# Loading the first kept group in whole rows, four channels at a time, in a two-pass whitening and gating kernel

### What does this kernel compute?

```python
m = jnp.mean(x, axis=(0, 2, 3), keepdims=True)
xn = x - m
T = jnp.transpose(xn, (1, 0, 2, 3)).reshape(G, gs, -1)       # 16 groups of 16 channels
f_cov = jnp.einsum('gin,gjn->gij', T, T) / N
L = jnp.linalg.cholesky((1.0 - EPS) * f_cov + EPS * eye)
Linv = jsl.solve_triangular(L, jnp.broadcast_to(eye, (G, gs, gs)), lower=True)
x = einsum('gij,gjn->gin', Linv, T)                          # back to B, C, H, W

y = jnp.mean(x, axis=(2, 3))
y = relu6(jnp.einsum('rc,bc->br', w_guide, y))
y = jnp.einsum('cr,br->bc', w_fuse, y)
y = relu6((y - bn_mean) * lax.rsqrt(bn_var + 1e-5) * bn_gamma + bn_beta)
return x + y[:, :, None, None]
```

### What does the change do?

Kept group 0 is one part instead of two. Its 16 transfers carry four channels of whole rows (784 pixels) instead of eight channels of half rows. ACT splits it with 16 activations of a whole row instead of 32 of half a row, DVE with 4 subtractions instead of 8, and PE's 196 matmuls wait for all of its `lo`. `kept_summed` therefore counts four parts instead of five, and the loads of tiles 0 to 3 all wait for the whole of group 0. The addition of the two halves' sums goes.

```diff
-    ENDS = [[0, JB // 2, JB], [0, 98, 156, JB]]
-    QUANTA = [[2, 2], [2, 1, 1]]
+    ENDS = [[0, JB], [0, 98, 156, JB]]
+    QUANTA = [[4], [2, 1, 1]]
...
-            def split_kept(g, e):
+            def split_kept(g, e, first=0, end=GS):
 
                 k0, k1 = ENDS[g][e], ENDS[g][e + 1]
-                for c in range(0, GS, LO_C):
+                for c in range(first, end, LO_C):
...
             last = len(ENDS[1]) - 2
-            split_kept(0, 0)
+            split_kept(0, 0, 0, 8)
             dve.wait_ge(cov_ready, G - 1)
             take_last_moments(GH - 2, 0)
-            split_kept(0, 1)
+            split_kept(0, 0, 8, 16)
             dve.wait_ge(cov_ready, G)
             take_last_moments(GH - 2, 1)
             split_kept(1, 0)
-            step(nc.vector.tensor_tensor(accumulated(0, 0), accumulated(0, 0), accumulated(0, 1), ALU.add))
-            dve.sem_inc(first_sums_ready, 1)
             dve.wait_ge(kept_summed, part_index(1, 0))
             take_last_moments(GH - 1, 0)
...
                         pe.wait_ge(fuse_ready, 1)
-                        pe.wait_ge(first_sums_ready, 1)
```

More of the change, by code:

```diff
@@ L244, in whiten_and_gate @@
         kept_summed = sem("kept_summed")
-        first_sums_ready = sem("first_sums_ready")
         last_sums_ready = sem("last_sums_ready")
```

### What did one profiled run look like?

One profiled execution on the slowest core, in us unless ns is written; L12 is line 12 of the kernel. 1 busy time (PEld: TensorE's weight loads), 2 busy tenths in 40 slices (PEclk: granted clock), 3 DMA queues, 4 the chain that ended last, 5 costly groups with the idle time before them and its releaser, 6 DMA issues.

```text
span 724.8 us, 12388 instructions
## 1 busy us (share of the span) xinstructions
PE 586.9 (81%) x4721; PEld 430.2 (59%) x4721; DVE 422.2 (58%) x506; ACT 382.8 (53%) x852; POOL 0.7 (0%) x6
## 2 busy tenths in 40 slices
PE   0487678978768989999999999999989899897300
PEld 0486678878768979555666566656555555554100
DVE  5888989898989986444444444444444444343100
ACT  5888889898798960344444444444333333333100
POOL 0000000000000000000000000000000000000000
PEclk9998987989899999999999999999999999999755
DMA  9999999999999999699999999999999999999997
GB/s 337 410 407 408 410 410 410 410 410 409 410 410 390 373 405 390 235 419 428 429 429 430 430 428 428 429 428 431 429 430 426 430 429 430 429 430 427 427 408 297
DMA packets 64190, 296.00 MB, mean 408 GB/s; under 512 B 6360, under 2 KB 16672, under 8 KB 50208
## 3 DMA queue, kind: packets, MB, share of 16 engines
q1 hardware_dynamic: 55296, 205.54, 70.5%
q10 hardware_dynamic: 8864, 90.05, 29.3%
HBM read 192.81 MB, written 102.76 MB: 408 GB/s over the span
## 4 chain that ended last, share of the span: by engine, by line
PE 39%; DMA 25%; SPq 16%; issue 4%; DVE 4%; ACT 4%; ACTq 0%; DVEq 0%
PE ps L851 26%; DMA out_dram<-tiles 15%; SPq L341 12%; DMA tiles<-in_x_dram 7%; PE ps L789 6%; SPq L365 4%; DVE tiles L575 3%; PE ps L926 3%; DMA chunks<-in_x_dram 3%; ACT tiles L421 3%; PE ps L841 2%; PE ps L913 2%; ACT tiles L436 1%; ACT tiles L441 0%; DVE tiles L584 0%
## 5 line engine op out<-in xcount | busy, mean ns | idle before, releaser
L789 PE MATMUL ps<-tiles 128*128 128x128 f16 x3136 | 193.7, 228 | 62.5 <-DVE tiles L575 59.8
L789 PEld LDWEIGHTS ps<-tiles 128*128 128x128 f16 x3136 | 191.0, 103 | 65.7 <-issue 64.8
L575 DVE TENSOR_TENSOR tiles<-chunks,tiles 128x3136 f16<-128x3136 f32 x56 | 190.8, 3423 | 21.0 <-ACT tiles L421 20.8
L421 ACT ACTIVATE tiles<-chunks 128x784 f16<-128x784 f32 x224 | 188.9, 845 | 25.9 <-DMA chunks<-in_x_dram 12.2
L851 PE MATMUL ps<-tiles,weights 128*128 128x448 f32 x448 | 174.1, 540 | 0.0
L851 PE MATMUL ps<-tiles,small 128*128 128x448 f32 x336 | 134.3, 552 | 16.3 <-DMA tiles<-in_x_dram 16.3
L476 ACT ACTIVATE tiles<-ps,bias 128x448 f32<-128x448 f32 x112 | 70.9, 634 | 120.1 <-PE ps L851 110.8
L851 PEld LDWEIGHTS ps<-tiles,weights 128*128 128x128 f32 x448 | 82.7, 190 | 71.5 <-issue 70.8
L750 DVE TENSOR_SCALAR tiles<-ps,bias 128x448 f32<-128x448 f32 x112 | 76.6, 684 | 78.5 <-PE ps L851 78.5
L476 ACT ACTIVATE tiles<-ps,small 128x448 f32<-128x448 f32 x84 | 53.3, 634 | 109.6 <-PE ps L851 109.6
L851 PEld LDWEIGHTS ps<-tiles,small 128*128 128x128 f32 x336 | 62.4, 191 | 75.9 <-issue 54.6
(11 more groups left out here) (114 smaller groups left out, 90.5 us busy)
## 6 DMA issues: line engine op xcount, KB each, us to landing
chunks<-in_x_dram SPq DMA_DIRECT2D x248, 392.0 KB, 11.7
tiles<-in_x_dram SPq DMA_DIRECT2D x56, 1568.0 KB, 16.0
out_dram<-tiles ACTq DMA_DIRECT2D x53, 1568.0 KB, 30.8
out_dram<-chunks SPq DMA_DIRECT2D x8, 1568.0 KB, 26.1
out_dram<-tiles ACTq DMA_DIRECT2D x3, 896.0 KB, 7.5
out_dram<-tiles ACTq DMA_DIRECT2D x3, 672.0 KB, 7.2
chunks<-in_x_dram SPq DMA_DIRECT2D x4, 464.0 KB, 9.3
chunks<-in_x_dram SPq DMA_DIRECT2D x4, 320.0 KB, 6.5
```

What stands on the lines that cost most here:

```text
L421: nc.scalar.activation(hi[s][:, c], chunk_kw[:, slot, c % CH], ACT.Identity, accum_out=sums[:, bass.ds(i * (2 * GS) + (s * GS + c), 1)]).t ...
L575: nc.vector.tensor_tensor(lo[s][:, c:c + LO_C], chunk_kw[:, slot, u * LO_C:(u + 1) * LO_C], hi[s][:, c:c + LO_C], ALU.subtract).then_inc(l ...
L789: last = nc.tensor.matmul(cov[s], parts[:, s, k, :], parts[:, s, k, :], start=(k == 0), stop=(k == JB - 1))
```

### How fast was the old version?

| | before |
|---|---|
| time, median of 3 runs | 727.15 us (727.14 to 727.42) |
| the profiled execution, its own time | 726.91 us |
| its span in the trace | 724.8 us |
| PE busy | 586.9 us (81%) |
| DVE busy | 422.2 us (58%) |
| ACT busy | 382.8 us (53%) |
| DMA, mean over the span | 408 GB/s |
| ACT activation of one channel's whole row (L421), mean | 845 ns |
| ACT activation of half a row (L436), mean with the 232-pixel form | 482 ns |
| DVE subtraction of four whole rows (L575), mean | 3423 ns |

### Faster or slower?

The kernel needs nearly the same time, 0.42% more.

The changed kernel takes 730.21 us (median of 5 runs, 728.55 to 731.23) against 727.14 us (5 runs, 726.28 to 727.42); the ratio is 1.0042, with a 95% interval of 1.0024 to 1.0059. It is slower, by 3.1 us.

What follows compares the result with a forecast made beforehand. One chain from the kept groups to the first store was taken to set the time, with PE finishing last. 727.15 + 1.5 (late start) + 1.6 (half clock), less a little for the clock behind: 730.0 us, range 728.0 to 731.6.

Steps and rivals of the forecast that it cites:

- The late start of PE: PE on kept group 0: waits for all four subtractions, starts at 247.6, ends at 270.5 instead of 269.0, 1.5 us later.
- the clock term: PE's start on group 0: after a 4.1 us gap the granted clock is at half for the first part, adding 1.6 us.
- The loads of tiles 0 to 3 start some 6 us later, and idle DMA takes that up: Tile loads: start some 6 us later, at no cost, as DMA lies idle from 289 to 295 anyway.
- The larger packets bring the rows in about 1 us sooner, for nothing: Loads of the last kept rows: landing about 1 us sooner only shortens work ahead of PE.
- The rival: Transfer awaited at 255.88 sets the chain and PE keeps up; earlier landing gives 1.2 us, 726.0 us; faster by over 0.2%: 0.06.
- The clock may give something back in the chain behind: Chain behind the kept groups, where the clock also fell for 3 us: may give back a little of the loss.

### Why was the prediction right, and where one term was off?

The forecast was 730.0 us, slower; measured were 730.21 us (727.14 for the kernel before) and, again, 730.11 (727.36). The late start of PE was right. That the total was met so closely is in part luck: the clock term was counted in full but came in only one of two traces, and a part of the measured loss came from where the forecast had none.

The main cause of the loss is the late start of PE on group 0. A matmul of this pass needs 4 pixels of all 16 channels. Loading and splitting whole rows, four channels at a time, makes the first pixel ready only when the last channel is. In halves of the row, PE had 98 matmuls to do while the second half was split; in whole rows it waits, and then has 392 matmuls and the totals in front of it with nothing left to wait for. Making PE wait for both halves in the kernel before, with all else as it was, took 730.82 us against 727.36. With the last subtraction of group 0, and so PE's wait for it, left out, the changed kernel took 725.76 us against 727.16, though that also takes 3.4 us of work off DVE.

- **PE starts at 247.6 and ends 1.5 us later.** Right: 248.03, and 270.73 instead of 268.99, 1.74 us later. The forecast reached the start by another road, ACT beginning at 229.8 when PE frees the buffer. In the trace ACT began at 229.16 and then waited for each batch of four channels (229.16, 233.01, 236.93, 240.89), so the transfers set the pace of group 0. The two roads happened to end within 0.3 us of each other: the last subtraction ended at 247.89, the forecast had 247.6.
- **The gap of PE brings the half clock, 1.6 us more.** Right in size, wrong in being certain, and in the gap, forecast at 4.1 us. In one trace of the changed kernel the 294 matmuls took 18.20 us after a gap of 4.50, in another 16.57 us after 2.89. The forecast took the group before to be done at 243.5; in the second case that group had itself run slowly, 12.74 us instead of 11.12, which moved its end to 245.14 and shortened the gap. The Trainium skill, "TensorE: Matmul & The Clock Gate", Part 1, says that the clock's default state is throttled and activity releases it, and that the number of slow matmuls of one and the same kernel varies from run to run. The two traces agree, with 16.57 and 18.20 us for the same work.
- **So the measured loss of 3.1 us is a mixture.** In the profiled execution 1.74 us came from the start, none from the clock there, and 1.0 us from the second pass, which took 436.8 us against 435.8. Over eight traces of six kernels the second pass took 435.4 to 437.2 us, in no order that follows the change (436.7 us in the fastest but one), so I take that for wander of the execution, not for a cost; what makes it isn't shown. The share of executions with the slow start isn't known: two traces of the changed kernel show one of each kind.
- **The loads of tiles 0 to 3 start some 6 us later, and idle DMA takes that up.** Right that it costs nothing; they started 4.6 us later, at 259.17 instead of 254.53. Holding them back in the kernel before, to 260.17 us instead of 254.53, gave 726.8 us against 727.36.
- **The larger packets bring the rows in about 1 us sooner, for nothing.** Right: 254.71 instead of 255.88 us. The rival, that this would give 726.0 us, fails because PE is the last to finish: DVE waits 1.18 us for it before it takes the last moments.
- **The clock may give something back in the chain behind.** It didn't in the two traces of the changed kernel: the 116 identity matmuls beside the factorization took 14.8 us in both, as before. They took 13.2 us when PE's start was late in the kernel with halves and when only the tile loads were late. The second pass was long in these two traces, 437.2 and 436.7 us, so whether such a gain passes to the end in full, as the forecast assumed of the whole chain, is open.

Filling PE's gap with 16 matmuls brought the changed kernel to 727.42 and 728.26 us. Its two traces confirm the full clock behind the filling, but not the whole gain; what else came with it is open.

### What carries over to other kernels?

When a consumer needs every channel of a pixel, cut its input along the pixels, not along the channels: larger transfers and fewer instructions are worth nothing if the consumer's first piece arrives with its last. Before merging two parts, look for what the slowest engine of the stage did between them, and how much work it has left afterwards; here 98 matmuls ran during the wait. And count idle time in front of an engine as a reserve too: before the change PE waited 2.2 us ahead of its next part, and in one trace of the kernel with halves a slow start of 1.6 us disappeared into that wait; the change spent this reserve.

### What did the runs show of the hardware?

- The matmul groups of the first pass took 11.1 us or 12.4 to 14.0 us. A fast group leaves a longer gap, and in all eight traces the next one, after a gap of 4.5 us or more, was slow. The reverse doesn't hold: behind slow groups, after gaps of 2.9 to 3.0 us, some took 11.11 us and some 12.74, and up to four slow ones followed each other.
- A slow start is a loss only where PE has no idle time behind it to take it up: 1.6 us of it came through as 0.27 us in the kernel with halves, and whole in the changed one.
- The clock also fell while PE was busy. In the kernel before, PE had no gap from 270 us on, and the granted clock was 0.50 from 272 to 275 us. The 116 identity matmuls there took 14.8 us in six traces and 13.2 us in two.
- Reads of half rows (1,568 bytes a piece) moved 381 GB/s between 234 and 246 us in the kernel before, reads of whole rows (3,136 bytes) 409 GB/s between 229 and 237 in the changed one:

```profile
234.00:246.00 12.00, 12.00 (x218) 12.00 (x216) 11.01 (x9) 12.00 (x48) 0.00 (x0) 1.00 1.06 381
...
229.00:233.00 4.00, 0.60 (x7) 0.61 (x8) 3.54 (x2) 3.47 (x8) 0.00 (x0) 0.94 1.03 409
233.00:237.00 4.00, 4.00 (x50) 4.00 (x48) 3.58 (x2) 3.54 (x9) 0.00 (x0) 0.63 1.03 409
```

  The first is a stretch of the kernel before, the other two are of the changed kernel. The columns are the start and end, the length, busy time of PE, PEld (PE's weight loads), DVE, ACT and POOL, the granted clock, the DMA share and GB/s. Group 0's 6.4 MB at these two rates are 1.2 us apart, an estimate from these rows, close to the 1.17 us of the earlier landing.
